# Scores of 16-head attention: three 16-bit products per head replaced by one 32-bit product, on eight cores

**Profiler page.** How to read it: one execution, slowest core, us unless ns; L and a number is a source line. 1 busy time by engine, 2 the same in 40 slices (tenths; PEclk the granted TensorE clock), 3 DMA queues, 4 the chain that set the end, 5 groups by cost and what they waited for, 6 DMA issues and landing times.

```text
span 273.1 us, 10740 instructions; the slowest of 8 cores (267.4 to 273.1 us)
## 1 busy us (share of the span) xinstructions
PE 231.2 (85%) x4072; PEld 196.0 (72%) x4072; DVE 231.3 (85%) x598; ACT 212.2 (78%) x450; POOL 216.5 (79%) x309
## 2 busy tenths in 40 slices
PE   1106965588999997999999999999999999899695
PEld 1104744376888986897888888988898889698584
DVE  3821699798999999999899999999899989857852
ACT  2585897296999997898889988997979798858522
POOL 8289779297999998699899997788997869675230
PEclk9999997797999999999999999999999999999979
DMA  3954722727599985979979989879988999999780
GB/s 93 263 150 153 189 48 50 170 82 130 95 146 174 163 156 106 149 103 240 177 143 136 138 140 114 158 80 163 130 152 137 143 112 169 158 143 148 125 166 19
DMA packets 118824, 37.62 MB, mean 138 GB/s; under 512 B 111955, under 2 KB 117185, under 8 KB 118773
## 3 DMA queue, kind: packets, MB, share of 16 engines
q1 hardware_dynamic: 118645, 36.93, 79.2%
q0 software_dynamic: 128, 0.00, 0.0%
HBM read 7.85 MB, written 0.52 MB: 31 GB/s over the span
## 4 chain that ended last, share of the span: by engine, by line
PE 65%; DVE 10%; DMA 8%; POOL 7%; issue 5%; SPq 3%; ACT 1%; POOLq 0%; ACTq 0%
PE ring L1381 39%; PE ring L1507 7%; PE ring L1578 7%; DMA turned<-p_parts 5%; PE ring L1562 3%; PE ring L1442 3%; PE ring L1457 2%; DMA turned<-in_mask_S_fk_dram 2%; DVE max_g L1170 2%; POOL wk_m L532 2%; DVE wv_g L1031 1%; PE ring L1424 1%; DVE k_four L1034 1%; DVE early L1245 1%; DVE probs_g L1177 1%
## 5 line engine op out<-in xcount | busy, mean ns | idle before, releaser
L532 POOL TENSOR_TENSOR p_parts_g<-probs_g,p_parts_g 128x640 f16<-128x640 f32 (+1 forms) x32 | 42.7, 1356 | 12.3 <-ACT probs_g L840 12.3
L532 POOL TENSOR_TENSOR p_parts<-probs_m,p_parts 128x462 f16<-128x462 f32 (+1 forms) x48 | 45.1, 944 | 8.8 <-ACT probs_m L899 8.8
L1381 PE MATMUL ring<-ctx_four,wk_m 128*128 128x308 f16 x192 | 34.2, 317 | 16.3 <-POOL wk_m L532 13.2
L1381 PE MATMUL ring<-wv_m,ctx_four 128*103 128x512 f16 (+1 forms) x144 | 36.8, 394 | 2.6 <-DVE wv_m L1031 2.6
L1381 PEld LDWEIGHTS ring<-ctx_four,wk_m 128*128 128x128 f16 x192 | 18.9, 103 | 23.0 <-issue 13.4
L745 ACT ACTIVATE q_m<-ring 128x512 f16<-128x512 f32 x32 | 19.0, 597 | 11.6 <-PE ring L1381 10.7
L1381 PEld LDWEIGHTS ring<-wv_m,ctx_four 128*103 128x103 f16 (+1 forms) x144 | 18.2, 131 | 13.0 <-issue 4.0
L893 ACT ACTIVATE p_parts<-probs_m 128x462 f16<-128x462 f32 (+1 forms) x48 | 26.1, 544 | 1.3 <-DMA turned<-p_parts 0.8
L532 POOL TENSOR_TENSOR v_tile<-v_copy,v_tile 103x512 f16<-103x512 f32 (+1 forms) x24 | 27.0, 1126 | 0.0
L1214 DVE TENSOR_REDUCE max_m<-ring 128x6 f32<-128x462 f32 (+1 forms) x48 | 26.4, 577 | 0.7 <-PE ring L1507 0.7
L1221 DVE TENSOR_TENSOR probs_m<-ring,max_m 128x462 f32<-128x462 f32 (+1 forms) x48 | 26.2, 574 | 0.0
(11 more groups left out here) (156 smaller groups left out, 659.8 us busy)
## 6 DMA issues: line engine op xcount, KB each, us to landing
st_m<-in_L_xattn_Wk_dram SPq DMA_DIRECT2D x4, 512.0 KB, 5.7
st_m<-in_L_xattn_Wv_dram SPq DMA_DIRECT2D x4, 512.0 KB, 4.2
st_m<-in_L_xattn_Wq_dram SPq DMA_DIRECT2D x2, 512.0 KB, 6.1
st_m<-in_L_xattn_Wo_dram SPq DMA_DIRECT2D x2, 512.0 KB, 9.0
v_fourth<-v_tile SPq DMA_DIRECT2D x8, 105.6 KB
p_tg<-p_parts_g SPq DMA_TRANSPOSE x48, 3.3
turned<-p_parts SPq DMA_TRANSPOSE x48, 4.3
out_dram<-x_nat SPq DMA_DIRECT2D x8, 64.0 KB, 2.9
```

The lines of the kernel that those rows point to most:

```text
L532: return pool.tensor_tensor(out, in_, hi, ALU.subtract)
L1381: ins = pe.matmul(out, a(x), b(y), start=(i == 0), stop=(i == len(passes) - 1))
```

**Old kernel.**

| what | us |
|---|---|
| time, median of 3 (275.94 to 279.12) | 277.84 |
| span of the profiled execution, slowest core | 273.1 |
| spans of the eight cores | 267.4 to 273.1 |
| TensorE busy (85% of the span) | 231.2 |
| VectorE busy (85%) | 231.3 |
| GpSimd busy (79%) | 216.5 |
| ScalarE busy (78%) | 212.2 |
| chain that ended last | TensorE 65%, VectorE 10%, DMA 8%, GpSimd 7%, issue 5% |

**Computes.**

```python
def _L1_xattn_ref(hidden_states, encoder_hidden_states, mask_A, mask_B, Wq, Wk, Wv, Wo, bo, ...):
    HEADS, HEAD_DIM, SUPPRESS = 16, 64, 20.0
    q = hidden_states @ Wq            # (64, 128, 1024), then split in heads
    k = encoder_hidden_states @ Wk    # (64, 77, 1024)
    v = encoder_hidden_states @ Wv
    logits = jnp.einsum('bhqd,bhkd->bhqk', q, k) * HEAD_DIM ** (-0.5)
    logits = logits + col_bias[None, None, :, :]   # -20 * (1 - mask) on two keys each
    probs = jax.nn.softmax(logits, axis=-1)
    out = jnp.einsum('bhqk,bhkd->bhqd', probs, v)
    return out.reshape(B, HW, HEADS * HEAD_DIM) @ Wo + bo + hidden_states
```

**Change tried.** Queries and keys of the multi-head layers are kept as 32-bit floats: ScalarE's copy out of PSUM now writes 32 bits, the two low halves on VectorE are gone (with their waits), and a bank is free once ScalarE has copied it. Each head is one product with 32-bit operands. The 16 products of an item run through the chunks in two streams, one per half of the partitions, in alternation: the odd heads in the order mixed chunks, then 0 to 5, the even heads 0 to 5, then mixed chunks. The wait inside the block is on a new semaphore that counts the odd heads' mixed products, two pairs into the block. The bytes of the two tiles are the same as before.

```diff
             return ("ym_added", j + 1) if layer(j) == 0 else ("out", j - NB + 1)
         per, name = {"ct": (1, "ct_lo"), "kv": (1, "kv_lo"), "q": (1, "q_mix"), "vp": (1, "vp_copy"), "sg": (SB, "sg_sub"),
                      "og": (1, "og_norm"), "ot": (1, "ot_lo"), "yg": (1, "yg_added"),
-                     "mk": (1, "mk_lo"), "mq": (2, "mq_lo"), "v": (2, "v_copied"), "sm": (SB, "sm_sub"),
+                     "mk": (1, "mk_copied"), "mq": (2, "mq_copied"), "v": (2, "v_copied"), "sm": (SB, "sm_sub"),
                      "om": (SB, "om_norm"), "to": (OT, "to_lo")}[kind]
         return name, per * j + k + 1
 
...
         o_ng = sb("o_ng", [P, P], F32)
         o_tg = sb("o_tg", [P, 2, T], F16)
 
-        q_m = sb("q_m", [P, 2, NOC, T], F16)
-        k_four = [sb(f"k_four{n}", [P, 2, NOC, FOUR, S], F16) for n in range(2)]
+        q_m = sb("q_m", [P, NOC, T], F32)
+        k_four = [sb(f"k_four{n}", [P, NOC, FOUR, S], F32) for n in range(2)]
         v_tile = [sb(f"v_tile{n}", [P, 2, H, MD + 1], F16) for n in range(3)]
         v_copy = [sb(f"v_copy{n}", [P, BANK], F32) for n in range(2)]
         p_parts = sb("p_parts", [P, H, 2, P], F16)
...
                 act.wait_ge(sems["mk_raw"], u + 1)
                 if kq >= 2:
                     act.wait_ge(sems["sm_raw"], SB * FOUR * (kq - 1))
-                high(k_four[kq % 2][:, HI, c, :, :], ring[:, bank("mk", u), 0:FOUR * S].rearrange("p (n s) -> p n s", s=S), 1.0).then_inc(sems["mk_hi"], 1)
+                high(k_four[kq % 2][:, c, :, :], ring[:, bank("mk", u), 0:FOUR * S].rearrange("p (n s) -> p n s", s=S), 1.0).then_inc(sems["mk_copied"], 1)
 
             def queries_m(m, k):
                 act.wait_ge(sems["mq_raw"], 2 * m + k + 1)
                 if m:
                     act.wait_ge(sems["sm_raw"], SB * m)
-                high(q_m[:, HI, k * TURN:(k + 1) * TURN, :], ring[:, bank("mq", m, k), :].rearrange("p (c t) -> p c t", t=T), 1.0).then_inc(sems["mq_hi"], 1)
+                high(q_m[:, k * TURN:(k + 1) * TURN, :], ring[:, bank("mq", m, k), :].rearrange("p (c t) -> p c t", t=T), 1.0).then_inc(sems["mq_copied"], 1)
 
             def high_values_m(u):
                 t, k = divmod(u, 2)
...
                 dve.scalar_tensor_tensor(out=x_f[st][:, :], in0=ring[:, bank("yg", g), 0:T], scalar=Y_SCALE, in1=x_f[st][:, :],
                                          op0=ALU.mult, op1=ALU.add).then_inc(sems["yg_added"], 1)
 
-            def keys_m(kq, c):
-                u, k = kq * NOC + c, k_four[kq % 2]
-                dve.wait_ge(sems["mk_hi"], u + 1)
-                rest(k[:, LO, c, :, :], ring[:, bank("mk", u), 0:FOUR * S].rearrange("p (n s) -> p n s", s=S), k[:, HI, c, :, :]).then_inc(sems["mk_lo"], 1)
-
-            def queries_m(m, k):
-                cs = slice(k * TURN, (k + 1) * TURN)
-                dve.wait_ge(sems["mq_hi"], 2 * m + k + 1)
-                rest(q_m[:, LO, cs, :], ring[:, bank("mq", m, k), :].rearrange("p (c t) -> p c t", t=T), q_m[:, HI, cs, :]).then_inc(sems["mq_lo"], 1)
-
             def maximum_m(m, k):
                 h0, h1 = HEAD_BANKS[k]
                 dve.wait_ge(sems["sm_raw"], SB * m + k + 1)
...
                 if is_item(n):
                     maximum_g(n, 0)
-                if n == 0:
-                    keys_m(0, 4)
...
-                if is_item(n - 2):
-                    queries_m(n - 2, 0)
...
-                if FOUR <= n + 2 < ITEMS:
-                    keys_m((n + 2) // FOUR, 2 * ((n + 2) % FOUR))
...
                                         [(lambda i: wq_m[w][:, i, c * P:(c + 1) * P], lambda i: x_sm[m % 2][:, i, :])])
                 ins.then_inc(sems["mq_raw"], 1)
 
-            def score(m, at, x, y, stop):
+            def score(m, at, stop):
                 (kq, i), k, (c, a) = divmod(m, FOUR), bank_of_head(at), divmod(HEAD_AT[at], HPC)
                 rows, col = slice(a * MD, (a + 1) * MD), (at - HEAD_BANKS[k][0]) * S
-                return pe.matmul(ring[:, bank("sm", m, k), col:col + S], q_m[rows, x, c, :], k_four[kq % 2][rows, y, c, i, :],
+                return pe.matmul(ring[:, bank("sm", m, k), col:col + S], q_m[rows, c, :], k_four[kq % 2][rows, c, i, :],
                                  start=False, stop=stop)
 
             def scores_m(m):
...
                     rows = slice(32 * k, 32 * k + 6)
                     pe.matmul(ring[:, banks[k], 0:(h1 - h0) * S].rearrange("p (h s) -> p h s", s=S), bias_l[rows, :],
                               bias_r[w][rows, :].unsqueeze(1).to_broadcast([6, h1 - h0, S]), start=True, stop=False)
-                pe.wait_ge(sems["mk_lo"], NOC * (m // FOUR + 1))
-                pe.wait_ge(sems["mq_lo"], 2 * (m + 1))
-
-                for at in range(MIXED_AT, MIXED_AT + len(MIXED)):
-                    for x, y in PAIRS:
-                        score(m, at, x, y, False)
-                for c in range(HEADS_B):
-                    for x, y in PAIRS:
-                        for a in range(HPC):
-                            last = c == HEADS_B - 1 and x == LO
-                            ins = score(m, a * HEADS_B + c, x, y, last)
-                            if last:
-                                ins.then_inc(sems["sm_raw"], 1)
-
-            def rest_of_scores_m(m):
-
-
-                pe.wait_ge(sems["sm_raw"], SB * m + HPC)
-                for at in range(MIXED_AT + len(MIXED), H):
-                    for x, y in PAIRS:
-                        ins = score(m, at, x, y, at == H - 1 and x == LO)
-                ins.then_inc(sems["sm_raw"], 1)
+                pe.wait_ge(sems["mk_copied"], NOC * (m // FOUR + 1))
+                pe.wait_ge(sems["mq_copied"], 2 * (m + 1))
+
+                chunks = ([*range(HEADS_B), *MIXED], [*MIXED, *range(HEADS_B)])
+                for i in range(NOC):
+                    if chunks[0][i] == MIXED[0]:
+                        pe.wait_ge(sems["sm_part"], m + 1)
+                    for a in (1, 0):
+                        c = chunks[a][i]
+                        at = a * HEADS_B + c if c < HEADS_B else MIXED_AT + a * len(MIXED) + c - HEADS_B
+                        done = c == HEADS_B - 1 or (a == 0 and c == NOC - 1)
+                        ins = score(m, at, done)
+                        if done:
+                            ins.then_inc(sems["sm_raw"], 1)
+                        elif c == NOC - 1:
+                            ins.then_inc(sems["sm_part"], 1)
 
             def weighted_m(m, k):
 
...
                     values_g(n - 1)
                 if is_item(n - 2):
                     scores_m(n - 2)
-                    rest_of_scores_m(n - 2)
                 if is_item(n + 2):
                     keys_values(n + 2)
                 if n == 0:
```

More of the change, by code:

```diff
@@ L347, in build @@
             "ct_raw", "kv_raw", "q_raw", "vp_raw", "sg_raw", "og_raw", "ot_raw", "yg_raw",
-            "mk_raw", "mq_raw", "v_raw", "sm_raw", "om_raw", "to_raw", "ym_raw",
+            "mk_raw", "mq_raw", "v_raw", "sm_part", "sm_raw", "om_raw", "to_raw", "ym_raw",
             "x_first", "ct_hi", "kv_hi", "q_hi", "vp_copy", "pg_hi", "pg_exp", "ot_hi", "sq_hi",
-            "mk_hi", "mq_hi", "v_hi", "v_copied", "pm_hi", "pm_exp", "to_hi", "out", "w_hi", "w_ready", "gqa_hi", "picks_ready", "bias_ready",
+            "mk_copied", "mq_copied", "v_hi", "v_copied", "pm_hi", "pm_exp", "to_hi", "out", "w_hi", "w_ready", "gqa_hi", "picks_ready", "bias_ready",
             "ct_lo", "kv_lo", "q_mix", "ms", "sg_max", "sg_sub", "og_rcp", "og_norm", "ot_lo", "yg_added",
-            "mk_lo", "mq_lo", "sm_max", "sm_sub", "om_rcp", "om_norm", "to_lo", "ym_added",
+            "sm_max", "sm_sub", "om_rcp", "om_norm", "to_lo", "ym_added",
             "w_lo", "w_scaled", "gqa_lo", "scaled_q", "masks_ready", "tokens_hit", "bias_hits", "rows_ready",
@@ L1271, in _ @@
                     maximum_g(n, 1)
-                if n == -3:
-                    keys_m(0, 0)
                 if is_item(n):
@@ L1276, in _ @@
                     shift_g(n, 0)
-                if n == -3:
-                    keys_m(0, 1)
                 if is_item(n):
@@ L1289, in _ @@
                     split_half(2, 0)
-                if is_item(n - 2):
-                    queries_m(n - 2, 0)
-                if n == 1:
-                    keys_m(0, 6)
                 if n == 0:
@@ L1297, in _ @@
                     denominators_m(n - 4, 2)
-                if is_item(n - 2):
-                    queries_m(n - 2, 1)
                 if n == 3:
@@ L1334, in _ @@
                     shift_m(n - 2, 1)
-                if n == -3:
-                    keys_m(0, 2)
                 if is_item(n - 2):
                     maximum_m(n - 2, 2)
-                if n == -1:
-                    keys_m(0, 3)
                 if is_item(n - 1):
@@ L1350, in _ @@
                     denominators_m(n - 3, 0)
[L1351 to L1356, removed]
                 if is_item(n - 1):
```

**Outcome.** The edit cost 1.9% of the run time.

Before 277.15 us (median of 4), after 281.67 us (279.92 to 283.57, median of 4); the ratio is 1.0189 with a 95% interval of 1.0116 to 1.0263. The change made the kernel slower by 4.5 us. The profiled execution after took 279.92 us; its slowest core had a span of 278.1 us. The ratios and intervals of this document, and the spans averaged over several runs, leave out slow runs: those over 1.5% above the fastest of their kernel, or with one die longer than the other at a lower clock.

A forecast was written before the change was run, and what follows sets the result against it. The prediction took TensorE, full and in a fixed order, to bound the kernel from 60 to 250 us. It summed 277.8 + 4 (dearer score products) - 7 (relief of VectorE) to 275 us, range 265 to 292.

The forecast's parts named there:

- Why TensorE was the pace: From 60 to 250 us TensorE sets the pace, busy for 39.7 of 40 us from 140, in a fixed order.
- The step on the size of the block: Score products of an item on TensorE: 16 times 107 ns of paired loads, near 1.75 us, 0.26 more; +4 us over 16 items.
- the forecast's other case: Score products on TensorE: the load hides behind 64 ns of streaming, 1.1 us per item and -6 us instead.
- The stall in the old block: Score products on TensorE: the stall between 42 products and the 6 unpaired ones, within 1.48 us per item, goes.
- The step on the relief: VectorE loses 64 subtractions, 36 us; 5 to 8 us come back from the widest gap, short pieces before later blocks, and the start.
- The 16.0 us between two score blocks: Widest gap between score blocks, 96.8 to 112.8 us, where neighbours need 12.9 to 14.1; part of what can come back.
- The rival: Score products on TensorE: both streams' loads run in turn, 3.4 us per item, +31 us, about 303; slower by over 1%: 0.32.

**Why the prediction was wrong: both terms of its sum.**

The prediction was 275 us: 277.8, plus 4 for TensorE, less 7 for VectorE. The kernel took 281.67. The forecast of a gain failed, because the cost was put at half of what it is, and of the gain little or nothing exists.

**The main cause.** The scores of an item now take 2.00 us of TensorE's time instead of 1.48, and TensorE is the engine that has no time to spare: from 140 to 180 us it was busy for 39.72 of 40 us before and is busy for 40.00 now. 16 times 0.52 is 8.3 us. With the 32-bit products alone, the subtractions being kept on VectorE, the kernel took 2.78% more than before (2.01 to 3.55%), 7.7 us. That is the whole of the loss and more.

**Why TensorE was the pace.** This reading was right. From the seventh to the thirteenth score block the versions with 16-bit products need 80.7 us (mean of the cores), and those with the full 32-bit products in two alternating streams need 83.8, whether VectorE carries the subtractions or not, on every core.

**The step on the size of the block: mis-sized.** The mechanism was as forecast: two loads and two matmuls per 32-bit product, a pair of loads every 107 ns or so, the two halves side by side. With the halves one after the other the block took 3.40 us, so the overlap is real; with 39 instead of 77 columns streamed the 32 loads took the same 1.86 us, so loads are the bound, and the forecast's other case, 6 us gained because streaming would set the pace, is out. The 107 ns do not follow from the record lengths that the forecast named for them (190 ns and 93 ns), yet they were close. But the forecast took 16 times 107 ns and 0.04 us for the ends, 1.75 us. The load steps are 111 ns, 1.67 us from the first load's start to the last one's; then come the last load in full (0.19 us) and its product, and the chain shows 2.00. The block is 0.52 us dearer than the old one, not 0.26, and over 16 items the term is 8 us and not 4. The stall in the old block (the wait before the last six products) did go, as said; it was inside the 1.48.

The Trainium skill has the load in "TensorE: Matmul & The Clock Gate", section "LDWEIGHTS (loading the stationary operand)": columns divided by 1.2 in ns, whatever the rows, which is 107 ns for 128. The steps here were 111 ns with 64 rows and 32-bit operands, so the trace agrees to 4%. The same page of the Trainium skill, in "Weight-path perf modes — Fast Weight Load (FWL) and DoubleRow", says that the faster load does not apply to 32-bit weights; the 188 ns of a 32-bit load record against the 93 of a 16-bit one fit that. The Trainium skill, "TensorEngine Tiling (Array Packing)", section "Key Properties", says that different tiles can load and multiply in parallel; here the loads of the two halves start 7 ns apart, and undoing the pairing cost 1.40 us per block.

**The step on the relief: it fell.** The prediction gave 5 to 8 us back because VectorE was busy for 39.2 of 40 us and stood on the chain ahead of score blocks. 36 us of work did leave VectorE (its busy time, in which overlapping records count once, fell from 231.3 to 203.1), and with that alone changed (16-bit products kept in number and order, low halves gone) the time moved by a ratio of 0.9979 (0.9937 to 1.0021), 0.6 us. The waits of TensorE for low halves went, and other waits grew in their place (us, mean of the eight cores, one execution each):

| TensorE waited for | before | low halves gone, 16-bit products | after |
|---|---|---|---|
| low halves of keys and queries | 4.0 | 0 | 0 |
| output of the GQA layer, VectorE (o_ng) | 2.0 | 4.4 | 4.6 |
| transposed probabilities, DMA (turned) | 4.0 | 5.0 | 4.5 |
| p_tg by DMA, x_sm and v_packed by GpSimd | 0.8 | 2.2 | 1.5 |
| nothing that the profile names | 0.4 | 1.6 | 0 |

With the low halves gone from the 16-bit kernel, the other rows grew by 6 us against the 4.0 that went; after the change they grew by 3.4. These sums are of one execution, and the last row differs from core to core (0 to 3.5 us). Three things were misread:

- A step of VectorE on the chain was taken for lost time of TensorE. Before the change TensorE waited for a low half of the queries only twice, 1.0 us in all, and once for one of the keys. These are waits of TensorE on the slowest core before (us in all, times, longest):

```profile
PE ring L1381 <- DVE k_four L1034: 3.1, 1, 3.1
PE ring L1464 <- DVE o_ng L1189: 3.1, 1, 3.1
...
PE ring L1507 <- DVE q_m L1034: 1.0, 2, 0.6
```

- At the start, the wait for a low half of the keys (3.1 us) is gone after the change, and the next one has grown by 2.4 on the slowest core. Its waits after the change:

```profile
PE ring L1347 <- POOL wk_m L532: 12.8, 1, 12.8
...
PE ring L1430 <- DVE o_ng L1189: 5.5, 1, 5.5
```

  On the eight cores that next wait is between 3.0 and 5.5 us after the change. The first score block begins at 58.4 us instead of 58.6 (mean of the cores). On the chain ahead of that block stands, before as after, GpSimd's low half of a weight (2.10 and 2.09 us), which the change does not touch.

- The 16.0 us between two score blocks was seen on the slowest core and taken as a VectorE backlog that every core would be rid of. At that place the seven other cores had 14.1 or 14.2 us, what the gaps from the eighth block to the ninth and from the tenth to the eleventh also are (14.1 on every core), and after the change all eight have 14.65, the 0.5 us of the dearer block more. On the slow core one VectorE instruction, the scaling of a weight, took 3.08 us (at most 1.30 on the other cores; why is open), and TensorE waited 1.1 us for what came behind it (timelines of VectorE and of TensorE):

```profile
103.59 3.08 DVE L1132 TENSOR_SCALAR st_m<-st_m 128x1024 f32<-128x1024 f32 x1
```

```profile
107.81 0.38 PE L1424 MATMUL ring<-v_gqa,picks 77*128 77x36 f16 x8 [1.12 <-DVE early L1245]
```

**The sum as measured.** Products +7.7 us; the relief 0.6 us measured with 16-bit products (nothing by the mean span of the cores) and 2.5 with 32-bit ones (the difference of the ratios 1.0278 and 1.0189; 2.6 by the mean spans); the change in all +4.5 by the medians, +5.2 by the ratio. What stays open is how much of the relief is real with 32-bit products: by the ratios the difference is smaller than its uncertainty, and where it shows in the traces, with the subtractions kept, it goes with a fall of the clock near 60 us on five cores.

**The other side.** The rival, 303 us (its terms, 277.8 + 31 - 5, give 304) by loads of the two halves one after the other, was a fair warning about the order of the products: with that order forced the kernel took 318.4 us, 22 of the 36.7 us more by the longer blocks; the rest goes with a lower clock (0.918 to 0.929 against 0.969 to 0.988), which was not isolated. It did not happen in the change itself, because its order alternates the halves.

**What to carry to other kernels.**

An engine that is 98% busy is not the pace if another one is at 99 to 100% in a fixed order: taking 36 us of work from VectorE alone gave 0.6 us, because other waits of TensorE grew, and adding 8 us to TensorE alone cost 7.7. Price a change of product type by weight loads as well as by columns: 48 16-bit products of 77 columns took 1.48 us and 16 32-bit ones 2.00, the latter bound by loads alone, so there fewer keys gain next to nothing (1.97 us with half of them). Before a gap on the slowest core is booked as a gain, look at whether the other cores have it.

**What the runs showed of the hardware that was not expected.**

- On the same half of the rows a 32-bit load follows the one before after 112 ns, although a product of 77 columns follows each, and the distance is the same with 39 columns: the load runs beside the streaming of its own half.
- The granted clock can fall while TensorE has no gap: behind the 3.4 us block on one half after the other it went from 1.00 to 0.50 for three to four us, and it did so even behind a 1.97 us block with 39 columns, here on core 0 of that run (three windows of 1 us, the block ended at 142.64 us):

```profile
142.00:143.00 1.00, 1.00 (x24) 0.95 (x23) 0.76 (x2) 0.87 (x2) 1.00 (x1) 1.00 1.72 38
143.00:144.00 1.00, 1.00 (x11) 0.88 (x9) 1.00 (x3) 0.49 (x3) 1.00 (x2) 0.69 0.66 141
144.00:145.00 1.00, 1.00 (x5) 0.60 (x4) 1.00 (x3) 0.96 (x2) 1.00 (x2) 0.50 1.27 290
```

  With these products of 39 columns the cores stood at 0.957 to 0.964 over the span, and the kernel took 282.8 us against 281.67 although its blocks were 0.03 us shorter. That the clock makes this difference is read from the windows and was not isolated.
